# Attention with a masked softmax: the order of a kernel's start-up, and the place of the row powers in its loop

## The chip, the core and the metric

One core of a Trainium2 chip runs the kernel. The metric is the device time of one execution in microseconds; the median of three runs is given. The engines are named as in the profile: PE (matmul) with PEld (its weight loads), DVE (vector), ACT (scalar), POOL (GpSimd) and SP, which here only issues DMAs.

## The reference

6144 rows of x attend to 6144 rows of `input` through a bilinear form, under a 0/1 adjacency mask. The result is added to x and each row is normalised.

```python
anchor_adj = jnp.einsum('md,de,ne->mn', x, weight, input)   # 6144 x 6144, d = e = 128
scores = jnp.where(adj > 0, anchor_adj, NEG_PAD)
atten = jax.nn.softmax(scores / 0.07, axis=1)
y = x + atten @ input
return (y - mean(y)) / sqrt(var(y) + 1e-5)                   # by row
```

## The kernel before

**Tiling.** Rows of x go in 12 groups of 512 (4 tiles of 128), the 6144 keys in 3 thirds of 2048. A group with a third is a unit: 36 units. A unit is 16 steps, in each of which PE makes one 128x512 block of scores (`scores_of`, three matmuls, lines 411 to 413, since each operand is kept as a high and a low f16 part) and one block of the product with the values (`product`, lines 429 to 431). There are 576 steps in all.

**One order for all engines.** Every engine walks the same step number t from -20 to the end, in an order written by hand; semaphores tie them. Scores run 20 steps ahead: at step t PE makes the scores number c = t + 20, two of which (a pair) fill one of two PSUM buffers S. DVE takes a pair at even t (`add_mask`, line 621: mask added, running maximum), and PE may write the next pair but one only when that is done: the even score of step t waits for DVE's `add_mask` of step t - 2. ACT makes the exponentials (line 489). Half of the tiles are transposed by PE (`turn_p`, line 388) and split in high and low by ACT and DVE (lines 502, 646); the other half are split in rows (lines 512, 656) and transposed by a DMA that SP issues (`turn_rows`, line 241). The product of step t is number t - 3, and the first of four waits for that DMA.

**POOL** makes the masks, two instructions for each half tile (lines 287, 289), up to eight half tiles ahead. Before each second half it waits for DVE's rows of an earlier chunk (`row_low_ready`, line 656).

**Keys at the start.** The keys come in 12 chunks of 512. Each is split (`v_high_part` on ACT, line 463; `v_low_part` on DVE, line 595), turned by PE in eight transposes (`turn_k`, line 376) and copied to `kT` by DVE (chunks 0 and 2, line 600) or ACT (line 467). Chunks 0 to 3 (K_EARLY) are turned ahead of the loop, chunk 4 on at every fourth step from t = -20 (`late_k_at`). Turned blocks of all kinds share three PSUM banks in the order of the list `turns`.

**Row powers.** For each group of rows DVE finds a power of two per row of x (`row_powers`, lines 580 to 584) and from it two scales (`row_scales`, lines 589 and 590), six instructions. POOL then scales x (`even_rows`, line 297), PE transposes it (`turn_x`, step 48g - 31) and multiplies by the weight (step 48g - 23). For group g the row powers stand at step 48g - 51, and POOL's part ahead of its tile 12g - 4.

**The end of a group.** When the last third of a group has been multiplied, DVE has more to do in the 16 steps after: sums at step 5 of them (lines 683 to 691), merging at 7 (line 671), the residual at 9 and 13 (line 699), and the statistics of the rows (lines 704, 705) at 10, 11, 14 and 15.

Of the kernel before, what the change touches and what calls it, by code (L numbers as in the profile page):

```python
# [32 lines left out]
def wait(eng, sem, value):  # L33
    if value > 0:
        eng.wait_ge(sem, value)


def build(nc, x, adj, inp, weight, out):
# [11 lines left out]
    GROUPS = M // (TILES * P)  # L50
# [7 lines left out]
    LEAD_IN = STEPS + 4  # L58
    KB = N // CH
    K_EARLY = 4  # L60
# [19 lines left out]
    with ctx:  # L80
# [59 lines left out]
        def o_at(t):  # L140
            return (t - 6) // STEPS - 1 if t % STEPS == 6 and 1 <= t // STEPS <= UNITS else None
# [7 lines left out]
            return g if (t + 23) % 48 == 0 and 1 <= g < GROUPS else None  # L149

        def rows_at(t):
            g = (t + 51) // 48
            return g if (t + 51) % 48 == 0 and 1 <= g < GROUPS else None

        def late_k_at(t):
            j = (t + LEAD_IN) // 4
            return K_EARLY + j if (t + LEAD_IN) % 4 == 0 and 0 <= j < KB - K_EARLY else None

        FIRST, LAST = -LEAD_IN, TURNS + 7
# [114 lines left out]
        @block.gpsimd  # L274
        def _(pool):
            steps = Steps(pool, pool_step)
            nc.gpsimd.memset(ident[:], 0.0).then_inc(zeroed, 1)
            pool.wait_ge(zeroed, 1)
            nc.gpsimd.affine_select(out=ident[:], in_=ident[:], compare_op=ALU.not_equal, fill=1.0, base=0,
                                    pattern=[[-1, P]], channel_multiplier=1).then_inc(ident_ready, 1)  # L280
            steps.done(nc.gpsimd.memset(half[:], -0.5))

            def make_mask(m):
                pool.wait_ge(adj_in[m % ADJ_RING], 16 * (m // ADJ_RING + 1))
                wait(pool, s_used, m - 2 * TILES + 1)
                half_mask = mask[:, m % (2 * TILES)]
                nc.gpsimd.tensor_scalar(half_mask, adj_sb[:, m % ADJ_RING], 1.0, 0.0, ALU.min, ALU.max).then_inc(clamped, 1)  # L287
                pool.wait_ge(clamped, m + 1)
                nc.gpsimd.tensor_scalar(half_mask, half_mask, BIG, -BIG, ALU.mult, ALU.add).then_inc(mask_ready, 1)  # L289

            def even_rows(g):
                pool.wait_ge(xres_in[g % X_RING], 16 * (g // X_RING + 1))
                pool.wait_ge(x_rec_ready, g + 1)
                if g:
                    pool.wait_ge(turned, turn_of["x", g - 1] + 1)
                for i in range(TILES):
                    last = nc.gpsimd.tensor_scalar(x_even[:, i], x_res[:, g % X_RING, i], x_rec[:, i:i + 1], 1.0,
                                                   ALU.mult, ALU.mult)
                last.then_inc(x_even_ready, 1)

            def normalize(g):
                pool.wait_ge(stats_ready, TILES * (g + 1))
                wait(pool, stored, 16 * g)
                steps.done(nc.gpsimd.tensor_scalar(rstd[:], meanvar[:, :, 1], 1.0, EPS, ALU.mult, ALU.add))
                steps.done(nc.gpsimd.tensor_tensor(rstd[:], rstd[:], half[:], ALU.pow))
                for i in range(TILES):
                    nc.gpsimd.tensor_scalar(o_sb[:, i], x_res[:, g % X_RING, i], meanvar[:, i, 0:1], rstd[:, i:i + 1],
                                            ALU.subtract, ALU.mult).then_inc(out_ready, 1)

            def root_variance(g):  # L310
                pool.wait_ge(stats_ready, TILES * (g + 1))
                steps.done(nc.gpsimd.tensor_scalar(rstd[:], meanvar[:, :, 1], 1.0, EPS, ALU.mult, ALU.add))
                nc.gpsimd.tensor_tensor(rstd[:], rstd[:], half[:], ALU.pow).then_inc(rstd_ready, 1)

            even_rows(0)
            for n in range(N_TILES):
                g, r = divmod(n, THIRDS * TILES)
                if r == 8 and g + 1 < GROUPS:
                    even_rows(g + 1)
                if r == 2 and g >= 2:  # L320
                    normalize(g - 2)
                if n == 1:
                    pool.wait_ge(v_low, K_EARLY)
                make_mask(2 * n)
                wait(pool, row_low_ready, n - 5)
                make_mask(2 * n + 1)
            normalize(GROUPS - 2)
            root_variance(GROUPS - 1)

        @block.tensor  # L330
        def _(pe):
# [8 lines left out]
            def take_bank(kind, index):  # L340
                n = turn_of[kind, index]
                if n < 3:
                    return T[n]
                was, at = turns[n - 3]
                if was == "p":
                    pe.wait_ge(low_ready, at + 1)
                elif was == "o":
                    pe.wait_ge(merged, at + 1)
                elif was == "x":
                    pe.wait_ge(xT_ready, at + 1)  # L350
                elif was == "q":
                    pe.wait_ge(qlow_set, at + 1)
                else:
                    k_is_set(pe, at)
                return T[n % 3]
# [15 lines left out]
            def turn_k(j):  # L371
                b = take_bank("k", j)[:].bitcast(f16)
                pe.wait_ge(v_low, j + 1)
                for h in range(2):
                    for i in range(CH // P):
                        last = nc.tensor.transpose(b[:, h * CH + i * P:h * CH + (i + 1) * P], v[h][:, j * CH // P + i], ident16[:])
                last.then_inc(turned, 1)

            def turn_p(part):
                C, first, at_once, D = parts[part]  # L380
                U, j = divmod(C, CHUNKS)
                b = take_bank("p", part)
                if j == 0 and first == 0:
                    pe.wait_ge(exp_done, TILES * (U + 1))
                for i in range(TILES - D):
                    for k in range(at_once):
                        at, of = (i * at_once + k) * P, j * CH + (first + k) * P
                        last = nc.tensor.transpose(b[:, at:at + P], scores[:, U % 2, D + i, of:of + P], ident[:])  # L388
                last.then_inc(turned, 1)

            def turn_back(U):
                b = take_bank("o", U)
                pe.wait_ge(oT_ready, U + 1)
                for i in range(TILES):
                    last = nc.tensor.transpose(b[:, i * P:(i + 1) * P], oT[:, i * P:(i + 1) * P], ident[:])  # L395
                last.then_inc(turned, 1)
# [41 lines left out]
            turn_magnitudes(2)  # L438
            spread_powers(2)
            pe.wait_ge(ident16_ready, 1)  # L440
            for j in range(K_EARLY):
                turn_k(j)
            for t in range(FIRST, LAST):
                if t in starts:
                    turn_p(starts[t])
                if o_at(t) is not None:
                    turn_back(o_at(t))
                if x_at(t) is not None:
                    turn_x(x_at(t))
                if q_at(t) is not None:  # L450
                    product_of_x(q_at(t))
                if late_k_at(t) is not None:
                    turn_k(late_k_at(t))
                if t + LEAD_IN < TURNS:
                    scores_of(t + LEAD_IN)
                for s in products_at(t):
                    product(s)

        @block.scalar
        def _(act):  # L460
            def v_high_part(j):
                blocks = slice(j * (CH // P), (j + 1) * (CH // P))
                nc.scalar.activation(v[0][:, blocks], v_raw[:, blocks], ACT.Copy, scale=k_scale[:]).then_inc(v_high, 1)
# [61 lines left out]
            for j in range(K_EARLY):  # L525
                v_high_part(j)
            copy_k(1)
            v_high_part(K_EARLY)
            copy_k(3)
            for t in range(FIRST, LAST):  # L530
                if t in starts:
# [21 lines left out]
        def _(dve):  # L553
# [38 lines left out]
            def v_low_part(j):  # L592
                dve.wait_ge(v_high, j + 1)
                blocks = slice(j * (CH // P), (j + 1) * (CH // P))
                nc.vector.scalar_tensor_tensor(out=v[1][:, blocks], in0=v_raw[:, blocks], scalar=k_scale[:],  # L595
                                               in1=v[0][:, blocks], op0=ALU.mult, op1=ALU.subtract).then_inc(v_low, 1)
# [138 lines left out]
            v_low_part(2)  # L735
            v_low_part(3)
            copy_k(2)
            v_low_part(K_EARLY)
            nc.vector.tensor_scalar(o_scale[:], wide[:, 1, 0:1], 2.0**-14 / PROB_SHIFT, None, ALU.mult)
            steps.done(nc.vector.tensor_scalar(e_scale[:], wide[:, 1, 0:1], wide[:, 0, 0:1], 2.0**-20 / TEMPERATURE,  # L740
                                               ALU.mult, ALU.mult))
# [1 line left out]
            for t in range(FIRST, LAST + STEPS):  # L743
# [20 lines left out]
                g = U // THIRDS if 0 <= U < UNITS and U % THIRDS == THIRDS - 1 else None  # L764
# [43 lines left out]
```

## Time and profile before

| | |
|---|---|
| median of 3 runs | 967.49 us (967.31 to 967.62) |
| profiled execution | 966.53 us, of which the profile's span is 964.7 us |
| busy, share of the span | PE 96%, DVE 91%, POOL 74%, ACT 67%, PEld 53% |

The profile shows one execution. Busy time says how long an engine had an instruction in hand; the idle time in front of an instruction is in brackets in the lists in order of time, with what ended it. An engine that is busy nearly always sets the time, unless it is late somewhere because of another: so both the total and the few stretches in which PE waits are to be read. The last matmul of a series is modelled, so the start of the next instruction tells more than a duration.

### The profile page before, as it was taken

Reading aid. Unit: us, or ns where it says so; the run is one execution under the profiler, and the core shown is the slowest. Engines: PE = TensorE matmul, PEld = TensorE weight load, DVE = VectorE, ACT = ScalarE, POOL = GpSimd, SP = SyncE. Lnnn points to the kernel's source line nnn. Section 1 sums busy time; section 2 is a strip of 40 time slices with the busy share of each in tenths; the row PEclk is TensorE's granted clock in tenths of the full one; section 3 lists DMA queues with packets and bytes.
Section 4 is the critical chain, followed back from the end, with each engine's and each line's share of the span. In section 5 each row is a group of like instructions: output and inputs, shape, how many; then the busy total and the mean of one; then the engine's idle time right before and its main releaser. Section 6 shows DMA issues by size and latency. Waiting matters only on the chain.

```text
span 964.7 us, 15722 instructions
## 1 busy us (share of the span) xinstructions
PE 924.5 (96%) x4926; PEld 508.1 (53%) x4926; DVE 875.0 (91%) x1641; ACT 650.5 (67%) x827; POOL 709.8 (74%) x699
## 2 busy tenths in 40 slices
PE   2789999999999999999999999999999999999995
PEld 1345555555555555555555555555555555555553
DVE  6898899899899899999999999989989989989985
ACT  2676766667666776766776766777666766667772
POOL 2998676976877877877787787687697687787620
PEclk9989999999999999999999999999999999999998
DMA  9699999999999999999999999999999999999953
GB/s 296 195 231 252 264 264 265 237 251 260 237 257 269 242 272 251 253 260 269 258 257 258 259 271 247 253 258 271 268 238 252 268 246 273 264 239 260 201 95 66
DMA packets 360131, 237.03 MB, mean 246 GB/s; under 512 B 304624, under 2 KB 323184, under 8 KB 360048
## 3 DMA queue, kind: packets, MB, share of 16 engines
q1 hardware_dynamic: 360048, 236.03, 101.3%
q8 instruction: 39, 0.64, 0.3%
q14 instruction: 44, 0.36, 0.1%
HBM read 157.35 MB, written 3.15 MB: 166 GB/s over the span
## 4 chain that ended last, share of the span: by engine, by line
PE 77%; DVE 13%; issue 7%; ACT 2%; DMA 0%; DVEq 0%; POOL 0%; POOLq 0%; ACTq 0%; SPq 0%
PE O L429 11%; PE O L431 11%; PE O L430 11%; PE S L411 10%; PE S L413 10%; PE S L412 10%; PE T L388 10%; DVE scores L621 5%; DVE rows L656 3%; DVE acc L671 1%; PE T L395 1%; PE T L369 1%; ACT scores L489 1%; DVE v_low L595 1%; DVE x_res L699 1%
## 5 line engine op out<-in xcount | busy, mean ns | idle before, releaser
L287 POOL TENSOR_SCALAR mask<-adj_sb 128x1024 bf16<-128x1024 int32 x288 | 327.9, 1139 | 179.5 <-DVE rows L656 152.5
L489 ACT ACTIVATE scores<-scores,nbias,e_row 128x2048 f32<-128x2048 f32 x144 | 301.6, 2094 | 149.9 <-DVE nbias L631 149.9
L289 POOL TENSOR_SCALAR mask<-mask 128x1024 bf16<-128x1024 bf16 x288 | 314.5, 1092 | 23.9
L646 DVE SCALAR_TENSOR_TENSOR pT<-T,pT 128x512 f16<-128x512 f32 x288 | 197.6, 686 | 52.5 <-ACT pT L502 47.1
L411 PE MATMUL S<-kT,qT_high 128*128 128x512 f16 x576 | 220.4, 383 | 1.9 <-DVE half_peak L621 1.8
L412 PE MATMUL S<-kT,qT_high 128*128 128x512 f16 x576 | 220.1, 382 | 0.0
L413 PE MATMUL S<-kT,qT_low 128*128 128x512 f16 x576 | 219.8, 382 | 0.0
L429 PE MATMUL O<-pT,v_high 128*128 128x512 f16 x576 | 218.3, 379 | 0.9 <-DVE pT L646 0.6
L431 PE MATMUL O<-pT,v_low 128*128 128x512 f16 x576 | 218.3, 379 | 0.0
L430 PE MATMUL O<-pT,v_high 128*128 128x512 f16 x576 | 218.3, 379 | 0.0
L502 ACT ACTIVATE pT<-T 128x512 f16<-128x512 f32 x288 | 168.3, 584 | 58.9 <-PE T L388 58.9
L656 DVE SCALAR_TENSOR_TENSOR rows<-scores,rows 128x1024 f16<-128x1024 f32 x144 | 186.0, 1292 | 0.0
L621 DVE CUSTOM_DVE_ANT_0 scores<-S,mask,half_peak 128x1024 f32<-128x1024 f32 x144 | 183.7, 1275 | 0.6 <-PE S L413 0.6
L388 PEld LDWEIGHTS T<-ident,scores 128*128 128x128 f32 x1152 | 144.1, 141 | 56.6 <-issue 1.3
L388 PE MATMUL T<-ident,scores 128*128 128x128 f32 x1152 | 173.3, 273 | 0.2 <-ACT scores L489 0.2
L512 ACT ACTIVATE rows<-scores 128x1024 f16<-128x1024 f32 x144 | 150.6, 1046 | 0.0
L621 DVE CUSTOM_DVE_ANT_0 scores<-S,mask,peak 128x1024 f32<-128x1024 f32 x96 | 122.4, 1275 | 0.4 <-PE S L413 0.4
L413 PEld LDWEIGHTS S<-kT,qT_low 128*128 128x128 f16 x576 | 56.7, 99 | 69.1 <-issue 2.0
L429 PEld LDWEIGHTS O<-pT,v_high 128*128 128x128 f16 x576 | 56.4, 98 | 68.1 <-DVE pT L646 0.8
L431 PEld LDWEIGHTS O<-pT,v_low 128*128 128x128 f16 x576 | 56.4, 98 | 68.0
L430 PEld LDWEIGHTS O<-pT,v_high 128*128 128x128 f16 x576 | 56.4, 98 | 66.9
L411 PEld LDWEIGHTS S<-kT,qT_high 128*128 128x128 f16 x576 | 56.7, 99 | 41.7 <-DVE half_peak L621 6.1
(77 smaller groups left out, 587.9 us busy)
## 6 DMA issues: line engine op xcount, KB each, us to landing
adj_sb<-in_adj_dram SPq DMA_DIRECT2D x288, 512.0 KB, 5.0
x_res<-in_x_dram SPq DMA_DIRECT2D x12, 256.0 KB, 3.4
out_dram<-o_sb SPq DMA_DIRECT2D x11, 256.0 KB, 3.3
scores<-in_L_gnn_input_dram SPq DMA_DIRECT2D x3, 768.0 KB, 7.6
pT<-rows SPq DMA_TRANSPOSE x144, 6.9
scores<-in_L_gnn_input_dram SPq DMA_DIRECT2D x1, 512.0 KB, 8.2
scores<-in_L_gnn_input_dram SPq DMA_DIRECT2D x1, 256.0 KB, 6.5
out_dram<-o_sb SPq DMA_DIRECT2D x2, 128.0 KB, 1.8
```

The lines of the kernel that those rows point to most:

```text
L287: nc.gpsimd.tensor_scalar(half_mask, adj_sb[:, m % ADJ_RING], 1.0, 0.0, ALU.min, ALU.max).then_inc(clamped, 1)
L289: nc.gpsimd.tensor_scalar(half_mask, half_mask, BIG, -BIG, ALU.mult, ALU.add).then_inc(mask_ready, 1)
L388: last = nc.tensor.transpose(b[:, at:at + P], scores[:, U % 2, D + i, of:of + P], ident[:])
L411: nc.tensor.matmul(b, qT[0][:, g % 2, rows], kT[:, 0, cols], start=True, stop=False)
L412: nc.tensor.matmul(b, qT[0][:, g % 2, rows], kT[:, 1, cols], start=False, stop=False)
L413: last = nc.tensor.matmul(b, qT[1][:, g % 2, rows], kT[:, 0, cols], start=False, stop=True)
L429: nc.tensor.matmul(O[:], v[0][:, n], high, start=(j == 0), stop=False)
L430: nc.tensor.matmul(O[:], v[0][:, n], low, start=False, stop=False)
L431: nc.tensor.matmul(O[:], v[1][:, n], high, start=False, stop=(j == STEPS - 1)).then_inc(pv_done, 1)
L489: nc.scalar.activation(p, p, ACT.Exp, bias=nbias[:, U % 2, i:i + 1], scale=e_row[:, U // THIRDS % 2, i:i + 1], accum_out=sums[:, U % 3, i: ...
L621: nc.vector.tensor_tensor_reduce(out=scores[:, U % 2, i, cols], in0=S[pair % 2][:], in1=mask[:, pair % (2 * TILES)], scale=1.0, scalar=bef ...
L656: nc.vector.scalar_tensor_tensor(out=rows[:, C % ROW_RING, 0:D, 1], in0=scores[:, U % 2, 0:D, j * CH:(j + 1) * CH], scalar=PROB_SHIFT, in1 ...
```

## The change

Three things are moved. PE makes the first pair of scores after the turns of chunks 0 and 1, and turns chunks 2 and 3 after it. Chunk 4 and all later ones are handled four steps later in the loop, on PE, ACT and DVE; the parts of chunk 4 that stood ahead of the loop are gone from there. The row powers of the next group stand 14 steps later, at step 48g - 37, and POOL's part of them three tiles later.

```diff
         def rows_at(t):
-            g = (t + 51) // 48
-            return g if (t + 51) % 48 == 0 and 1 <= g < GROUPS else None
+            g = (t + 37) // 48
+            return g if (t + 37) % 48 == 0 and 1 <= g < GROUPS else None
         def late_k_at(t):
-            j = (t + LEAD_IN) // 4
+            j = (t + LEAD_IN - 4) // 4
@@ gpsimd
-                if r == 8 and g + 1 < GROUPS:
+                if r == 11 and g + 1 < GROUPS:
                     even_rows(g + 1)
@@ tensor
-            for j in range(K_EARLY):
-                turn_k(j)
+            turn_k(0)
+            turn_k(1)
             for t in range(FIRST, LAST):
+                if t == FIRST + 2:
+                    turn_k(2)
+                    turn_k(3)
@@ scalar
             copy_k(1)
-            v_high_part(K_EARLY)
             copy_k(3)
@@ vector
             copy_k(2)
-            v_low_part(K_EARLY)
```

## Rows read from the trace of the kernel before

**Rows 1.** The page, busy time of each engine over the span.
```profile
PE 924.5 (96%) x4926; PEld 508.1 (53%) x4926; DVE 875.0 (91%) x1641; ACT 650.5 (67%) x827; POOL 709.8 (74%) x699
```

**Rows 2.** Waits of PE, whole span: us in total, times, longest.
```profile
PE S L411 <- DVE half_peak L621: 1.8, 9, 0.2
```

**Rows 3.** DVE in order of time, start-up: start us, duration us.
```profile
22.68 0.69 DVE L600 COPY kT<-T 128x1024 f16<-128x1024 f16 x1 [0.54 <-PE T L376]
...
25.23 0.69 DVE L600 COPY kT<-T 128x1024 f16<-128x1024 f16 x1 [0.53 <-PE T L376]
...
27.54 0.17 DVE L590 TENSOR_SCALAR ne_row<-e_row 128x4 f32<-128x4 f32 x1
30.33 1.23 DVE L621 CUSTOM_DVE_ANT_0 scores<-S,mask 128x1024 f32<-128x1024 f32 x1 [2.62 <-PE S L413]
...
49.17 0.68 DVE L580 TENSOR_REDUCE x_mag<-x_res 128x4 f32<-128x512 f32 x1
...
52.22 2.07 DVE L656 SCALAR_TENSOR_TENSOR rows<-scores,rows 128x1024 f16<-128x1024 f32 x1
54.21 1.27 DVE L621 CUSTOM_DVE_ANT_0 scores<-S,mask,peak 128x1024 f32<-128x1024 f32 x1
```

**Rows 4.** PE in order of time, start-up; idle before in brackets.
```profile
27.53 0.63 PE L411 MATMUL S<-kT,qT_high 128*128 128x512 f16 x1
...
30.09 0.63 PE L411 MATMUL S<-kT,qT_high 128*128 128x512 f16 x1
...
51.28 0.45 PE L411 MATMUL S<-kT,qT_high 128*128 128x512 f16 x1
...
56.99 0.38 PE L376 MATMUL T<-ident,v_high 128*128 128x128 f16 x4 [3.54 <-DVE v_low L595]
...
57.44 0.38 PE L411 MATMUL S<-kT,qT_high 128*128 128x512 f16 x1
...
62.14 0.38 PE L429 MATMUL O<-pT,v_high 128*128 128x512 f16 x1
```

**Rows 5.** Stretch: length; busy PE, PEld, DVE, ACT, POOL; granted clock, DMA, GB/s.
```profile
58.20:61.50 3.30, 3.30 (x12) 1.78 (x10) 3.30 (x6) 3.30 (x5) 3.12 (x4) 0.51 1.05 317
```

**Rows 6.** The first two transposing DMAs on SP's queue, issue time and landing.
```profile
L241 SPq DMA_TRANSPOSE pT<-rows x2: 4410/4476/4543, 51.4 to 57.0; - x2
...
DMA to landing us min/median/max: 6.4/6.8/7.2
```

**Rows 7.** DVE in order of time, around one group's statistics.
```profile
356.06 0.67 DVE L580 TENSOR_REDUCE x_mag<-x_res 128x4 f32<-128x512 f32 x1
...
357.59 1.23 DVE L656 SCALAR_TENSOR_TENSOR rows<-scores,rows 128x1024 f16<-128x1024 f32 x1
...
365.91 0.69 DVE L646 SCALAR_TENSOR_TENSOR pT<-T,pT 128x512 f16<-128x512 f32 x1 [1.03 <-ACT pT L502]
...
377.69 1.27 DVE L621 CUSTOM_DVE_ANT_0 scores<-S,mask,peak 128x1024 f32<-128x1024 f32 x1
...
380.35 1.28 DVE L621 CUSTOM_DVE_ANT_0 scores<-S,mask,half_peak 128x1024 f32<-128x1024 f32 x1
...
384.14 1.28 DVE L621 CUSTOM_DVE_ANT_0 scores<-S,mask,peak 128x1024 f32<-128x1024 f32 x1
...
391.56 0.69 DVE L646 SCALAR_TENSOR_TENSOR pT<-T,pT 128x512 f16<-128x512 f32 x1 [0.40 <-ACT pT L502]
```

**Rows 8.** PE in order of time, the same stretch.
```profile
379.03 0.39 PE L411 MATMUL S<-kT,qT_high 128*128 128x512 f16 x1 [0.20 <-DVE half_peak L621]
...
382.06 0.38 PE L411 MATMUL S<-kT,qT_high 128*128 128x512 f16 x1
...
385.74 0.38 PE L411 MATMUL S<-kT,qT_high 128*128 128x512 f16 x1
```

**Rows 9.** POOL in order of time, the same stretch.
```profile
378.97 1.04 POOL L289 TENSOR_SCALAR mask<-mask 128x1024 bf16<-128x1024 bf16 x1
```

**Rows 10.** All instructions of line 637: ns min, median, max.
```profile
L637 DVE SCALAR_TENSOR_TENSOR fall<-nbias x22: 161/402/741, 77.9 to 861.5; 128x4 f32<-128x4 f32 x22
```

## The prediction

> **What bounds the kernel now.** I read the page first: PE is busy 924.5 of 964.7 us, DVE 875.0 [rows 1]. Then PE's waits: after the start-up PE waits only nine times, 0.2 us each, for DVE's `add_mask` [rows 2]. From about 62 us on the kernel is PE's stream of matmuls and nothing else. So a change can gain only in the start-up, and can lose anywhere that PE is made to wait. The lists in order of time then give both places. In the start-up DVE holds PE back: PE stood idle for 3.54 us before it turned a chunk at 56.99 us (step 0), and had idle gaps before [rows 4]. In the loop I looked at one of the stretches in which PE waits 0.2 us, the end of a group: DVE's idle time ends at 365.91 and the next idle comes at 391.56 [rows 7]. DVE works through those 25 us without a pause, and PE takes its first score of a step at 379.03 the moment `add_mask` is done [rows 8].
>
> **The start-up, part by part.** *The first pair.* Two scores took 2.56 us (27.53 to 30.09) [rows 4]. Chunk 0's copy ends at 23.37 [rows 3], so they can start there and be done at about 25.95. Chunk 2's turn then follows them. It ended before its copy at 25.23 [rows 3]; a turn takes about 0.85 us at this pace (an estimate: eight steps of a quarter of a score's 0.43 us), so it started near 24.2 and now starts 1.8 us later. DVE's copy and the constants behind it move by 1.8 us. The last of them ended at 27.71 [rows 3]. Between that copy and them lay chunk 4's low part, which leaves; I take 0.7 us of the 1.8 us there for it. They now end at 28.8, and `add_mask` of the first pair, which waited for PE until 30.33 [rows 3], starts there: 1.4 us earlier. Bounds: 0, if a late copy eats it, and 2 us.
>
> *The later chunks.* DVE does each low part at t = -18, -14, ... before and after; only the chunk number differs, and in the steps below 0 there are five either way. Nothing changes there. The last one, chunk 11, moves into the filled stretch: PE's turn costs it 0.45 us (56.99 to 57.44) [rows 4]. Its copy is needed three steps later, and its low part on DVE stands directly ahead of the moved row powers of group 1.
>
> *Row powers of group 1.* They take DVE from 49.17 to 52.22, 3.05 us [rows 3], in front of `add_mask` at 54.21. Without them that `add_mask` needs pair 8, whose last matmul ended as the next one started at 51.28 [rows 4]: it starts at about 51.45, so 2.75 us are won, not 3.05. They come back at step 11, behind chunk 11's low part, where DVE has some slack: 0 to 1.5 us of wait on PE, I take 0.4.
>
> *What caps it.* The earlier end of the idle gap, 1.4 + 2.75 = 4.15 us, would let PE reach its first product, at 62.14 [rows 4], at 58.0, and earlier still if the stretch at half clock behind the 3.54 us gap (58.2 to 61.5, granted clock 0.51 [rows 5], so the 1.2 GHz level and 1.65 us lost) goes with the gap. But this product needs the first transposing DMA. SP issues it at 51.4, behind loads that wait for POOL's masks, which the change doesn't hasten, and it lands 6.4 to 7.2 us later [rows 6], at 57.8 to 58.6. So the gain at this point is 3.5 to 4.3 us; I take 3.9. Net of chunk 11's turn and the 0.4: **3.1 us won**, bounds 0 and 4.3.
>
> **The loop.** For g = 2 to 11 the row powers move from step 48g - 51 (step 13 of a unit in which DVE has little else) to 48g - 37. That is step 11 of the unit after a group's last third, in the midst of the residual and the statistics. There are ten such places (g = 1 has no finished group before it). Six instructions take 1.53 us there (356.06 to 357.59) [rows 7]. At the old place nothing is won: DVE's idle of 1.03 us at 365.91 had absorbed them before the busy stretch began [rows 7], and PE had no wait.
> At the new place they stand ahead of the `add_mask` that starts at 380.35 [rows 7]. PE's answer to `add_mask` comes 1.34 us after its start (377.69 to 379.03) [rows 7, 8]. So that one frees PE at 381.69, and PE needed it at 382.06 [rows 8]: a slack of 0.37 us. PE then waits 1.53 - 0.37 = 1.16 us. The next, 384.14 + 1.34 = 385.48 against 385.74 [rows 7, 8], has 0.26: PE's total delay becomes 1.53 - 0.26 = 1.27 us. After that DVE has slack again (idle at 391.56 [rows 7]) and loses no more, but PE has nothing in which to make up its delay. So 1.27 us for each group.
> *POOL.* It ends its masks at 380.01 [rows 9] and then must wait for the new row powers, about 1.3 us, so it is quiet while they run and they should keep their 1.53 us. Its `even_rows` and the mask behind them then move to about 381.4 to 385.1, beside DVE's fall, residual and rows of step 13. Line 637 takes 161 ns at least, 402 in the median, 741 at most [rows 10]: such an instruction is held up while POOL has one in hand, for at most one of POOL's (1.04 us [rows 9]). I add 0.3 us, bounds 0 and 1.04. POOL itself and `turn_x` are not late: masks are made up to eight half tiles ahead, and x is turned six steps after the row powers.
> The Trainium skill bears on this: "GPSIMD Engine Reference", section 8 (Key points), says that POOL shares its SBUF interfaces with DVE and contends with DVE instructions that have two SBUF inputs. By that rule each of the three kinds at step 13 could be held up, which at one POOL instruction for a group would make the sum 7.4 us higher. The spread of line 637 agrees with it [rows 10].
> The loop thus costs 10 x (1.27 + 0.3) = **15.7 us**.
>
> **Sum.** Profiled execution 966.53 (span 964.7 and 1.8 around it) + 15.7 - 3.1 = 979.1. The median of the runs is 0.96 above that execution: 980.1. I say 980.
>
> **Rivals.**
> - *Forecast, chance 0.68*: as above. Own range: from 10 x 1.16 - 4.3 = +7.3 (974.8) to 10 x 1.8 - 0 = +18 (985.5).
> - *POOL in the way at every group, 0.10*: each time one whole mask instruction, 1.27 + 1.04 = 2.3 us, +23 - 3.1: 987.5, at most 990.5. For it: the order fall, residual, rows meets the shifted mask. Against: 0.3 us in the median of such a wait.
> - *The clock falls, 0.07*: the new gaps bring PE to its 1.2 GHz level, as behind the 3.54 us gap, where it cost 1.65 us [rows 4, 5]. Ten times 1.65 on top: 996.5. Against: these gaps are 1.2 us and at once followed by full work. The Trainium skill, "TensorE: Matmul & The Clock Gate", section HAM oscillation, warns that idle gaps within a loop can throttle PE again and again; the trace has that only behind longer gaps [rows 4, 5].
> - *Faster, 0.10*: DVE's stretch takes the row powers without PE noticing, because the order of its waits has play that the list hides, such as `add_mask` starting earlier against PE than in the one group I read. Then only the start-up counts: 967.5 - 3.1 = 964.4. It decides where the cost falls below 0.3 us for a group (3.1 / 10). Against: PE already waits 0.2 us there, and the slacks are 0.37 and 0.26.
> - *No change, 0.05*: play in half of the groups or a smaller start-up gain and loss cancel: 967.5 or so.
>
> A measurement of this kernel tells 0.2% (1.9 us) from no change. Slower by more 0.85, within it 0.05, faster by more 0.10. The range 972.5 to 993 holds the forecast's own range and the POOL rival and leaves out clock, no change and faster.
>
> **What would show it.** In the profile of the changed kernel: the first `add_mask` near 29 us; the gap before step 0's turn below 1.5 us and the first product near 58.3; from about 150 us on, ten times, waits of PE line 411 for DVE line 621 of about 1.2 us in place of the nine of 0.2, directly behind lines 580 to 590; PE's busy time unchanged, its granted clock 1.00 in the loop. I am wrong if those waits stay at 0.2 us, if PE's clock falls behind them, or if the start-up gives nothing.

## The result and the profile after

The changed kernel takes 977.2 us (median of 6 runs, 976.3 to 977.94), beside 967.56 for the kernel before (6 runs, 966.97 to 969.36). The ratio is 1.0096, with a 95% interval of 1.0083 to 1.0109: about 1% slower. The profiled execution took 977.2 us, its span is 975.4 us, so 10.7 us above that of before. The prediction said 980.0 with a range of 972.5 to 993.

The page shows PE no busier than before, in a longer span [rows 1]:

```profile
PE 922.8 (95%) x4926; PEld 506.4 (52%) x4926; DVE 873.5 (90%) x1641; ACT 652.0 (67%) x827; POOL 705.7 (72%) x699
```

So the time went into waits of PE. Its list of waits for the whole span (us in total, times, longest) answers to [rows 2]. Lines of the changed kernel from DVE's part on are two higher than before, so its line 623 is `add_mask`:

```profile
PE T L376 <- DVE v_low L597: 10.1, 6, 2.5
PE S L411 <- DVE half_peak L623: 7.3, 10, 0.7
PE S L411 <- DVE peak L623: 6.9, 11, 0.8
...
PE O L429 <- issue: 2.0, 1, 2.0
```

The nine waits of 0.2 us for `add_mask` have become 21, 14.2 us in sum. One of the eleven for `peak` is in the start-up, the others come in ten pairs. The third kind, 2.0 us in front of a product, is new too and belongs to the start-up. PE's last waits, of 0.3 to 0.8 us for DVE and ACT in the last 40 us, are the same in both kernels.

**The start-up.** DVE in order of time, as in [rows 3] (start, duration):

```profile
27.09 0.69 DVE L602 COPY kT<-T 128x1024 f16<-128x1024 f16 x1 [2.37 <-PE T L376]
...
29.15 1.21 DVE L623 CUSTOM_DVE_ANT_0 scores<-S,mask 128x1024 f32<-128x1024 f32 x1
...
47.71 1.73 DVE L658 SCALAR_TENSOR_TENSOR rows<-scores,rows 128x1024 f16<-128x1024 f32 x1
49.37 1.27 DVE L623 CUSTOM_DVE_ANT_0 scores<-S,mask,peak 128x1024 f32<-128x1024 f32 x1
...
72.92 0.67 DVE L582 TENSOR_REDUCE x_mag<-x_res 128x4 f32<-128x512 f32 x1
...
75.74 0.97 DVE L592 TENSOR_SCALAR ne_row<-e_row 128x4 f32<-128x4 f32 x1
76.61 1.27 DVE L623 CUSTOM_DVE_ANT_0 scores<-S,mask,half_peak 128x1024 f32<-128x1024 f32 x1
```

The first `add_mask` starts at 29.15 where it was 30.33. The rows and `add_mask` of steps -3 and -2 follow at 47.71 and 49.37 without the row powers. Those now run from 72.92 to 76.61, 3.7 us, in front of another `add_mask`. PE in the same stretch, as in [rows 4]:

```profile
23.45 0.61 PE L411 MATMUL S<-kT,qT_high 128*128 128x512 f16 x1
...
27.84 0.39 PE L411 MATMUL S<-kT,qT_high 128*128 128x512 f16 x1
...
52.16 0.38 PE L376 MATMUL T<-ident,v_high 128*128 128x128 f16 x4 [0.55 <-DVE v_low L597]
...
57.78 0.38 PE L429 MATMUL O<-pT,v_high 128*128 128x512 f16 x1 [1.99 <-issue]
...
77.95 0.39 PE L411 MATMUL S<-kT,qT_high 128*128 128x512 f16 x1 [0.78 <-DVE peak L623]
...
79.90 0.38 PE L429 MATMUL O<-pT,v_high 128*128 128x512 f16 x1
```

The first pair of scores starts at 23.45. The gap before step 0's turn has shrunk from 3.54 to 0.55 us. PE then runs into a gap of 1.99 us before the first product at 57.78, which was at 62.14. What it waits for shows in the transposing DMAs, as in [rows 6]: the first is issued at 51.9 and lands 5.8 us later, 57.7.

```profile
L241 SPq DMA_TRANSPOSE pT<-rows x2: 3752/3925/4098, 51.9 to 57.6; - x2
...
DMA to landing us min/median/max: 5.8/6.0/6.2
```

Behind this gap the clock is again near its lower level of 1.2 GHz for one stretch (length; busy PE, PEld, DVE, ACT, POOL; granted clock 0.52, DMA, GB/s), as in [rows 5]:

```profile
58.00:61.50 3.50, 3.50 (x18) 2.42 (x17) 2.60 (x6) 2.32 (x3) 3.26 (x4) 0.52 1.09 283
```

So of the 4.36 us won at the first product, 1.66 go at once (the second product is 2.70 us ahead: 61.62 against 64.32 in the trace before). The turn of chunk 11 takes 0.44, and around the wait at 77.95 another 0.96 go. The product at 79.90 was at 81.20 before: 1.3 us are left.

**The loop.** The group shown in [rows 7] and [rows 8], in the changed kernel. DVE:

```profile
370.88 0.15 DVE L685 SCALAR_TENSOR_TENSOR total<-total,shrink 128x4 f32<-128x4 f32 x1
...
371.48 0.23 DVE L693 TENSOR_SCALAR rtotal<-rtotal,o_scale 128x4 f32<-128x4 f32 x1
...
379.18 1.28 DVE L623 CUSTOM_DVE_ANT_0 scores<-S,mask,peak 128x1024 f32<-128x1024 f32 x1
...
381.40 0.67 DVE L582 TENSOR_REDUCE x_mag<-x_res 128x4 f32<-128x512 f32 x1
...
383.42 1.28 DVE L623 CUSTOM_DVE_ANT_0 scores<-S,mask,half_peak 128x1024 f32<-128x1024 f32 x1
...
385.47 0.95 DVE L639 SCALAR_TENSOR_TENSOR fall<-nbias 128x4 f32<-128x4 f32 x1
...
388.01 1.27 DVE L623 CUSTOM_DVE_ANT_0 scores<-S,mask,peak 128x1024 f32<-128x1024 f32 x1
```

PE:

```profile
380.97 0.38 PE L411 MATMUL S<-kT,qT_high 128*128 128x512 f16 x1
...
384.77 0.39 PE L411 MATMUL S<-kT,qT_high 128*128 128x512 f16 x1 [0.61 <-DVE peak L623]
...
389.35 0.39 PE L411 MATMUL S<-kT,qT_high 128*128 128x512 f16 x1 [0.73 <-DVE half_peak L623]
```

POOL, which waits for the row powers before 382.85 and makes a mask from 384.24 on:

```profile
382.85 1.43 POOL L297 TENSOR_SCALAR x_even<-x_res,x_rec 128x128 f32<-128x128 f32 x4 [1.33 <-issue]
384.24 1.04 POOL L287 TENSOR_SCALAR mask<-adj_sb 128x1024 bf16<-128x1024 int32 x1
385.37 1.05 POOL L289 TENSOR_SCALAR mask<-mask 128x1024 bf16<-128x1024 bf16 x1
```

The row powers start at 381.40 and hold back the `add_mask` that now starts at 383.42. PE waits 0.61 us for it, and 0.73 us for the next one. Between them DVE's fall (385.47) took 0.95 us in place of 0.16: it ended at 386.42, together with the mask instruction that POOL had started at 385.37. But PE's wait of 0.20 us [rows 8] is gone: at 380.97 it finds its buffer free, 0.45 us early. The reason is further up. In the kernel before, DVE's sums met POOL's masks; DVE first, POOL second:

```profile
368.44 0.65 DVE L683 SCALAR_TENSOR_TENSOR total<-total,shrink 128x4 f32<-128x4 f32 x1
...
369.53 0.69 DVE L691 TENSOR_SCALAR rtotal<-rtotal,o_scale 128x4 f32<-128x4 f32 x1
```

```profile
361.16 1.41 POOL L297 TENSOR_SCALAR x_even<-x_res,x_rec 128x128 f32<-128x128 f32 x4
...
369.16 1.04 POOL L289 TENSOR_SCALAR mask<-mask 128x1024 bf16<-128x1024 bf16 x1
```

`even_rows` at 361.16 stood ahead of these masks, one of which ran from 369.16, so that line 691 took 0.69 us; line 683 met the mask before it. In the changed kernel the same two instructions take 0.15 and 0.23 us (370.88, 371.48), since POOL has no mask in hand there. Which of the moved parts set them free is taken up under "POOL's part alone". Of the three places in this stretch where DVE gained or lost time, the prediction had two.

### The profile page after: what moved, and what is told of

It is laid out like the page before. It is cut to its first block, busy times and chain, and to the rows that moved or that the text cites. A ratio compares the mean times of both kernels' runs of the same rounds, so it can differ in the third digit from the quotient of the medians.

```text
span 975.4 us, 15722 instructions
## 1 busy us (share of the span) xinstructions
PE 922.8 (95%) x4926; PEld 506.4 (52%) x4926; DVE 873.5 (90%) x1641; ACT 652.0 (67%) x827; POOL 705.7 (72%) x699
## 4 chain that ended last, share of the span: by engine, by line
PE 68%; DVE 18%; issue 10%; ACT 2%; POOL 0%; DMA 0%; DVEq 0%; POOLq 0%; ACTq 0%; SPq 0%
PE O L429 9%; PE O L431 9%; PE O L430 9%; PE S L411 9%; PE T L388 9%; PE S L412 9%; PE S L413 9%; DVE scores L623 6%; DVE rows L658 3%; DVE x_res L701 1%; PE T L395 1%; PE T L369 1%; DVE pT L648 1%; DVE acc L673 1%; ACT scores L492 1%
## 5 line engine op out<-in xcount | busy, mean ns | idle before, releaser
L287 POOL TENSOR_SCALAR mask<-adj_sb 128x1024 bf16<-128x1024 int32 x288 | 309.6, 1075 | 181.9 <-DVE rows L658 155.8
L289 POOL TENSOR_SCALAR mask<-mask 128x1024 bf16<-128x1024 bf16 x288 | 319.4, 1109 | 23.8
L658 DVE SCALAR_TENSOR_TENSOR rows<-scores,rows 128x1024 f16<-128x1024 f32 x144 | 190.2, 1321 | 0.0
L388 PEld LDWEIGHTS T<-ident,scores 128*128 128x128 f32 x1152 | 144.1, 141 | 57.7 <-issue 2.6
```

Of the source, the lines that this page charges most:

```text
L658: nc.vector.scalar_tensor_tensor(out=rows[:, C % ROW_RING, 0:D, 1], in0=scores[:, U % 2, 0:D, j * CH:(j + 1) * CH], scalar=PROB_SHIFT, in1 ...
```

## Experiments

Each kernel was timed in several rounds beside the kernel before on the same chip. In the first two sets the latter had a median of 966.03, in the last 966.62, and 967.56 beside the changed kernel. Medians of different sets can therefore be compared only to about 1.5 us; where less matters, the profiles or kernels of one set are used. A profile is of one execution, and those of one kernel lie up to 2.4 us apart.

### One half at a time

*The start-up edits alone*: row powers and POOL's part as before. To keep the last low part ordered ahead of the pair that overwrites it, one wait is added:

```diff
-            g = (t + 37) // 48
-            return g if (t + 37) % 48 == 0 and 1 <= g < GROUPS else None
+            g = (t + 51) // 48
+            return g if (t + 51) % 48 == 0 and 1 <= g < GROUPS else None
...
-                if r == 11 and g + 1 < GROUPS:
+                if r == 8 and g + 1 < GROUPS:
...
+                if pair == 15:
+                    dve.wait_ge(v_low, KB)
```

> Start-up edits alone (first pair of scores early, later key chunks four steps on); row powers and POOL's part of them stay where they were. One more wait of DVE on its own last low part stands ahead of the pair that overwrites it. Theory A (the loop's loss comes from the row powers alone; in the start-up DVE's chain sets PE, and the row powers of group 1 still take 3.05 us of it): the first add_mask starts near 29.15 as in the changed kernel, the gap of 3.5 us before step 0's turn and the slow stretch behind it stay, the first product comes 1.2 us earlier than before (near 60.9), chunk 11's turn gives 0.45 back, the loop has its nine waits of 0.2 us: about 966.8 us, 0.8 under the kernel before. Rival B (moving the key chunks into the filled steps is what costs in the loop): 972 or more, with waits of PE on add_mask over 0.5 us.

Measured: 965.93 us (11 runs), ratio 0.9997 (0.9988 to 1.0006). The gap before step 0's turn stayed at 3.5 us and the nine waits of 0.2 us were all that the loop had. Theory A holds for the loop. The gain of 0.8 us is not resolved: the profiled execution was the quickest of the 11, 1.9 us shorter in span than before, with its first product at 59.37 and not near 60.9, while the medians differ by 0.1.

*The row powers alone*, in the kernel before:

```diff
-            g = (t + 51) // 48
-            return g if (t + 51) % 48 == 0 and 1 <= g < GROUPS else None
+            g = (t + 37) // 48
+            return g if (t + 37) % 48 == 0 and 1 <= g < GROUPS else None
...
-                if r == 8 and g + 1 < GROUPS:
+                if r == 11 and g + 1 < GROUPS:
```

> The kernel before with only the row powers 14 steps later and POOL's part three tiles later. Theory A: the loop shows the same ten pairs of waits (0.61 and 0.73 us) as the changed kernel, 1.19 us for each group, +12; the start-up gains 2.75 us or up to the cap of the first transposing DMA at step 3: about -3; about 976.5 us (975 to 979). Rival B: most of the loss needs the later key chunks: 970 or less.

Measured: 977.1 us (4 runs), ratio 1.011 (1.0096 to 1.0123), with the ten pairs of waits. The whole loss is in this half. Line 683, which took 0.65 us in the kernel before, takes 0.15 here too:

```profile
371.01 0.15 DVE L683 SCALAR_TENSOR_TENSOR total<-total,shrink 128x4 f32<-128x4 f32 x1
```

*Only group 1's row powers moved*, all else as in the changed kernel:

```diff
-            g = (t + 37) // 48
-            return g if (t + 37) % 48 == 0 and 1 <= g < GROUPS else None
+            if t == 11:
+                return 1
+            g = (t + 51) // 48
+            return g if (t + 51) % 48 == 0 and 2 <= g < GROUPS else None
...
-                if r == 11 and g + 1 < GROUPS:
+                if r == (8 if g else 11) and g + 1 < GROUPS:
```

> The changed kernel, but only group 1's row powers are moved (step 11); from group 2 on they stand at their old step 48g - 51, and POOL's part of them too. Theory A: the start-up is that of the changed kernel (first product near 57.8, 1.3 us ahead of the kernel before from step 11 on), the loop is that of the kernel before: 966.2 us, with nine waits of 0.2 us. Rival B: the loss stays in part, 970 or more.

Measured: 965.3 us (11 runs), ratio 0.9987 (0.9979 to 0.9996); nine waits of 0.2 us. So the start-up as changed is worth 0.7 us by the medians and 1.3 by the ratio (0.4 to 2.0 by its interval). Moving the row powers of groups 2 to 11 as well costs 10.5 us by the two ratios (1.0096 and 0.9987), 11.8 by the two profiled spans (975.4 and 963.6).

### What a microsecond of DVE costs at the new place

```diff
+                steps.done(nc.vector.tensor_reduce(x_mag[:], x_res[:, g % X_RING], AX.X, ALU.max, apply_absolute_value=True))
                 steps.done(nc.vector.tensor_reduce(x_mag[:], x_res[:, g % X_RING], AX.X, ALU.max, apply_absolute_value=True))
```

> The changed kernel with the first instruction of the row powers (line 582, 0.67 us on DVE, 0.7 with its gap) done twice; the result is the same. Theory A (at the new place DVE's every instruction in front of add_mask is paid by PE in full, since PE already waits there twice in a group): the two waits of 0.61 and 0.73 us grow by 0.7 us in sum, 10 times 0.7 on top: about 984 us. Rival F (PE's waits have play, or come from POOL's order and not from DVE's load): under 980.5.

Measured: 984.29 us (4 runs), ratio 1.0188 (1.0174 to 1.0202). PE's waits in this kernel (line numbers one higher):

```profile
PE S L411 <- DVE peak L624: 13.3, 10, 1.3
...
PE S L411 <- DVE half_peak L624: 7.1, 10, 0.7
```

The first wait of each pair grew from 0.61 to 1.32 us (in the group shown above), so by 7.1 us in ten groups; the second stayed at 0.7. The medians are 7.1 us apart too, the spans 6.4, the ratios 8.9. PE pays for the added DVE instruction in full.

### POOL's part alone

The kernel before, with `even_rows` three tiles later and the row powers where they were:

```diff
-                if r == 8 and g + 1 < GROUPS:
+                if r == 11 and g + 1 < GROUPS:
```

> The kernel before, but POOL's even_rows stands three tiles later; DVE's row powers stay at 48g - 51. Theory C (POOL's even_rows at the old place pushed its masks into DVE's sums at step 5, which cost DVE 0.5 us in line 683 and 0.46 in line 691, and this made PE's nine waits of 0.2 us): those lines fall to 0.15 and 0.23 us as in the changed kernel, the nine waits vanish, about 1.8 us are won: 965.7. Rival D (the earlier, longer row powers upstream set the waits, not POOL): the waits stay and the time is 967.5. Rival E: the later even_rows collides with DVE elsewhere and PE waits more: over 968.

Measured: 968.23 us (11 runs), ratio 1.0018 (1.0009 to 1.0027). E came true, and C in half. The list of all instructions of line 691 (ns min, median, max) shows it set free, but line 683, in the group shown, took 0.76 us and not 0.15:

```profile
L691 DVE TENSOR_SCALAR rtotal<-rtotal,o_scale x11: 229/229/231, 141.0 to 899.9; 128x4 f32<-128x4 f32 x11
```

```profile
367.60 0.76 DVE L683 SCALAR_TENSOR_TENSOR total<-total,shrink 128x4 f32<-128x4 f32 x1
```

So `even_rows` had held up line 691. Line 683 is free only where the row powers have left their old place as well, as in the kernel of the row powers alone. The traces suggest how: POOL's masks wait for DVE's rows, which stand behind the row powers. The run of four mask instructions ahead of the sums began 3.66 us before line 683 in this kernel and 4.94 us before it in the changed one, where its last mask was done by then. No run moves the row powers and leaves `even_rows`.

The waits of 0.20 us are gone where they were. But the displaced masks now meet the residual: POOL's instruction at 381.45, DVE's pair at 381.30 (1.39 us in place of 0.60), and PE behind it:

```profile
381.45 1.11 POOL L289 TENSOR_SCALAR mask<-mask 128x1024 bf16<-128x1024 bf16 x1
```

```profile
381.30 1.39 DVE L699 SCALAR_TENSOR_TENSOR x_res<-acc,rtotal,x_res 128x128 f32<-128x128 f32 x2
```

```profile
385.09 0.39 PE L411 MATMUL S<-kT,qT_high 128*128 128x512 f16 x1 [0.37 <-DVE half_peak L621]
```

Nine waits of 0.37 us in place of nine of 0.2: where POOL's 1.4 us of `even_rows` stand has a say in which DVE instruction is held up.

### POOL busy beside the row powers

The changed kernel, with POOL making one more half mask first:

```diff
-                if r == 11 and g + 1 < GROUPS:
-                    even_rows(g + 1)
                 if r == 2 and g >= 2:
                     normalize(g - 2)
                 if n == 1:
                     pool.wait_ge(v_low, K_EARLY)
                 make_mask(2 * n)
+                if r == 11 and g + 1 < GROUPS:
+                    even_rows(g + 1)
```

> The changed kernel, but POOL makes one more half mask before it waits for the row powers, so that it is busy while DVE does them. Theory P (DVE's small instructions wait for POOL's current one): the six instructions take 2.5 to 3.6 us instead of 1.55, as those of group 1 did beside the masks; the fall behind them drops from 0.95 to 0.16 us; PE's waits sum to 1.6 to 2.6 us a group instead of 1.34: 980 to 990. Rival (their length doesn't depend on POOL): the row powers keep 1.55 us, the fall drops: 970 to 975.

Measured: 979.41 us (4 runs), ratio 1.0134 (1.012 to 1.0148). DVE in the group shown:

```profile
381.18 0.67 DVE L582 TENSOR_REDUCE x_mag<-x_res 128x4 f32<-128x512 f32 x1
381.88 0.55 DVE L583 TENSOR_SCALAR x_mag<-x_mag 128x4 f32<-128x4 f32 x1
...
382.67 0.90 DVE L586 TENSOR_SCALAR x_rec<-x_pow 128x4 int32<-128x4 int32 x1
...
383.80 0.29 DVE L706 BATCH_NORM_STATS2 bn<-x_res 128x6 f32<-128x128 f32 x1
...
386.32 0.16 DVE L639 SCALAR_TENSOR_TENSOR fall<-nbias 128x4 f32<-128x4 f32 x1
```

From 381.18 to 383.80 the six instructions take 2.62 us instead of 1.55, as two of them end only with POOL's mask instructions (at 382.4 and 383.6), and the fall is back at 0.16. PE waits once, 1.68 us, instead of 1.34 in two. The theory's range of 980 to 990 was missed by 0.6 us at its near end; the lengths are as it said.

### Another place for the row powers

As the kernel with only group 1 moved, but from group 2 on at step 48g - 55:

```diff
-            g = (t + 51) // 48
-            return g if (t + 51) % 48 == 0 and 2 <= g < GROUPS else None
+            g = (t + 55) // 48
+            return g if (t + 55) % 48 == 0 and 2 <= g < GROUPS else None
...
-                if r == (8 if g else 11) and g + 1 < GROUPS:
+                if r == (7 if g else 11) and g + 1 < GROUPS:
```

> As the kernel with only group 1's row powers moved, but from group 2 on the row powers stand at step 48g - 55 and POOL's even_rows one tile earlier than before (tile 12g - 5). Theory C2 (where POOL's even_rows stands decides which two-input instructions of DVE in the busy stretch meet a mask instruction: at tile 12g - 4 the sums of lines 683 and 691, at 12g - 1 the fall and the residual): at 12g - 5 POOL has caught up before the sums, line 691 falls from 0.69 to 0.23 us, the residual keeps 0.6, the nine waits vanish or halve: 0.9 to 1.8 us under the kernel that only moved group 1, about 964. Rival: a new collision takes their place, same as that kernel or more, 965.3 and up.

Measured: 970.9 us (5 runs), ratio 1.0048 (1.0034 to 1.0062): my expectation was wrong. PE in two stretches, this kernel's line 413 being the first matmul of a score:

```profile
355.05 0.39 PE L413 MATMUL S<-kT,qT_high 128*128 128x512 f16 x1 [0.64 <-DVE half_peak L625]
...
380.05 0.39 PE L413 MATMUL S<-kT,qT_high 128*128 128x512 f16 x1 [0.17 <-DVE half_peak L625]
```

The wait of 0.2 us at the group's end is still there (380.05), and one of 0.64 us has come, behind the row powers at their new place. Nineteen such waits sum to 7.5 us. Line 691 fell to 0.23 us as expected, but line 683 rose from 0.65 to 0.94. The step is four before the old one, behind the sums and the merging that each unit has at steps 5 and 7. I had looked only at the unit at the group's end.

### The first transposing DMAs

The changed kernel, with three DMAs one tile earlier in SP's order:

```diff
-                if n >= 8:
-                    turn_rows(n - 8)
+                if 7 <= n <= 9:
+                    turn_rows(n - 7)
+                if n >= 11:
+                    turn_rows(n - 8)
```

> The changed kernel, but SP issues the first three transposing DMAs one tile earlier in its order. Theory G (in the start-up the first product of the changed kernel waits 2 us for the first of these DMAs, and the slow stretch from 58 to 61.5 us follows from that gap): the first product comes near 55.8, no half clock after it, and of the 3.7 us that this is worth at most 1.5 us are kept, because DVE has only 0.9 and 0.4 us of idle time before the add_mask of step 12: 975.7 to 976.5. Rival H (the wait was for DVE's split and not for the DMA): no change, 977.2, first product still near 57.8.

Measured: 975.77 us (4 runs), ratio 1.01 (1.0086 to 1.0114). That is 1.4 us under the changed kernel by the medians, but no less by the ratios, so I go by the profiles: from step 14 on its products are 2.65 us ahead of the kernel before, those of the changed kernel 1.3, a gain of 1.35 us in one execution of each. PE's only waits between 52.5 and 82 us, and the stretch that had been slow:

```profile
57.62 0.38 PE L378 MATMUL T<-ident,v_high 128*128 128x128 f16 x4 [0.95 <-DVE v_low L599]
...
76.60 0.39 PE L413 MATMUL S<-kT,qT_high 128*128 128x512 f16 x1 [1.76 <-DVE peak L625]
```

```profile
57.70:61.50 3.80, 3.80 (x26) 2.21 (x26) 3.80 (x6) 3.62 (x5) 3.56 (x4) 1.00 0.97 270
```

The granted clock stays at 1.00 here. But it did so too in the kernels with the doubled instruction and with one more half mask, behind gaps of 2.04 and 2.00 us at the same place; in these and in this one it had been at 0.50 from 48 to 50 us instead, where the changed kernel had 1.00. So this run does not show that closing the gap kept the clock up. The first product is 6.7 us ahead of the kernel before, but 4.1 of that are given back by step 14: 0.95 and 1.76 us in waits for DVE, the latter instead of 0.78, 0.44 for chunk 11's turn, the rest in gaps too small for the list. So in the changed kernel the first DMA set the first product, and DVE's load of steps 4 to 12, row powers included, what was left of it at step 14.

The same edit on the kernel with the row powers at 48g - 55:

> The kernel with the row powers at 48g - 55 and even_rows at tile 12g - 5, with the three early transposing DMAs as well. Theory G: 0.7 to 1.5 us less than that kernel without them, about 963; the first product near 55.8 and no wait for a transposing DMA at the third chunk. Rival: the start-up is bound by DVE, no gain.

Measured: 970.15 us (5 runs), ratio 1.0039 (1.0027 to 1.0052): 0.75 us less, at the lower end. The first product came at 54.55 (near 55.8 was expected); the total of 963 was missed because the kernel under it had lost in the loop, as told above. And on the kernel with only group 1 moved:

> The kernel that moves only group 1's row powers, with the first three transposing DMAs issued one tile earlier. Theory G (as in the changed kernel, where the same edit gave 1.4 us): the first product near 55, no half clock behind it, the wait before step 14's scores grows to about 1.8 us; 963.9, 1.4 us less than the 965.3 without it. Rival: under 0.5 us less.

Measured: 964.19 us (7 runs), ratio 0.9974 (0.9962 to 0.9985): 1.1 us less than the 965.3 of the earlier set, between the two guesses and nearer to the theory's 1.4 (1.3 us by the ratios).

### A version that beats both

On top of that, `even_rows` behind the busy stretch, and the turn of x two steps later:

```diff
-            g = (t + 31) // 48
-            return g if (t + 31) % 48 == 0 and 1 <= g < GROUPS else None
+            g = (t + 29) // 48
+            return g if (t + 29) % 48 == 0 and 1 <= g < GROUPS else None
...
-                if r == (8 if g else 11) and g + 1 < GROUPS:
-                    even_rows(g + 1)
+                if n == 11:
+                    even_rows(1)
+                if r == 0 and g >= 2:
+                    even_rows(g)
```

> That kernel, and from group 2 on POOL's even_rows stands at tile 12g, behind the masks of the busy stretch, with the turn of x two steps later. Theory C3 (the nine waits of 0.2 us come from masks that even_rows displaces into DVE's two-input instructions; moved to tile 12g - 1 it displaced others): with no even_rows ahead of the sums and none ahead of the residual, line 691 takes 0.23, the residual's pair 0.6, and the nine waits vanish: 1.8 us less than the kernel before this one, about 962. Rival: x is scaled too late, PE waits for line 297 or its copies by 0.5 us or more in each group: no gain or a loss.

Measured: 962.02 us (5 runs), ratio 0.9951 (0.9938 to 0.9963). One wait of PE for `add_mask` is left, that of the start-up (the kernel's line 417 is the first matmul of a score):

```profile
PE S L417 <- DVE peak L629: 1.8, 1, 1.8
```

The nine waits, 1.8 us in sum, are gone, and the median is 2.2 us lower. Line 691 takes 0.23 us and the residual's pair 0.61, as expected; line 683 still takes 0.85. `even_rows` and the turn of x were moved together and not tried apart. It is the quickest of all, 4.6 us under the kernel before.

## Why the prediction was right, and where it was not

**What bounds the kernel**: right. PE's busy time did not change; the whole difference is waits.

**The loop: place and mechanism right, size 12.0 instead of 15.7 us.** Row powers took 1.55 us where 1.53 was said, PE waits directly behind them, ten times, and pays for DVE's time one to one (984.29 with one instruction doubled). The term of 0.3 us for POOL was too small: the fall lost 0.79 us, within the bounds of 0 and 1.04. The row that it was taken from [rows 10] holds 22 of the line's 24 instructions; the median of all 24 is 0.22 us, and in the group read it took 0.16. The step that failed is "at the old place nothing is won". DVE's idle time at 365.91 was read as proof that the old row powers left no trace behind it. But with `even_rows` and the row powers at their old places POOL's masks met lines 683 and 691. These two instructions lost 0.50 and 0.46 us, in a stretch where DVE's time is PE's. The change freed this, so PE reached the new row powers with a slack of 0.45 where it had waited 0.20. The kernel that moves POOL's part alone shows that line 691 was held up by `even_rows`; beside the kernel that moves the row powers too, it shows that line 683 needed both gone. The two errors work against each other. With the measured terms the prediction's own sum for a group is 1.55 for the row powers less 0.26 of slack, plus 0.79 for the fall, less 0.96 for the two lines, 1.12 us. PE's waits in the group shown rose from 0.20 to 0.61 + 0.73 = 1.34, by 1.14. With the first group, which had no wait before, ten times 1.34 less nine times 0.20 is 11.6 us. The products shift by 12.0 us between 140 and 862 us (from 1.3 ahead to 10.7 behind).

**The start-up: 1.3 instead of 3.1 us.** The first `add_mask` at 29.15 (predicted 28.8), the gap of 0.55 (below 1.5), and the cap by the first DMA all came as said; the first product came at 57.78 (58.3). So 4.4 us were won there, where 3.9 was taken, and chunk 11's turn cost its 0.45. The miss is in what comes behind. The sum had no loss behind the new gap, but the DMA's gap of 1.99 us was followed by 1.66 us lost at the lower clock. And group 1's row powers at step 11 took 3.7 us, not 1.53, with POOL making masks all the while, so 0.96 us went around step 14, 0.78 of it in one wait, where I had taken 0.4. The two losses do not simply add up: in the kernel with only group 1 moved the clock stayed at 1.00 at that place, PE waited 1.05 us for a DMA and 0.65 for `add_mask` instead, and the product of step 14 came at 78.68, beside 78.61 in the changed kernel. It is DVE that sets PE there.

**DVE beside POOL.** The Trainium skill, "GPSIMD Engine Reference", section 8 (Key points), names contention of POOL with DVE instructions in a two-port mode or with two SBUF inputs. The runs agree: the fall 0.16 to 0.95, the residual's pair 0.60 to 1.39, line 691 0.23 to 0.69, while `add_mask` (the form that takes up a running maximum) and line 646, which both take one input from PSUM, kept 1.28 and 0.69 us in all kernels. Line 691 has one tensor as input, in SBUF; whether it ran in a two-port mode no run shows. Of the three kinds at step 13 only the fall was held up in the changed kernel: the residual's pair took 0.60 us and the rows 1.21, so the 7.4 us more did not come.

**The rivals.** The clock did not fall behind waits of 0.6 and 0.7 us in the loop, nor behind the 1.7 us of the kernel with one more half mask: it is 1.00 from 100 to 900 us in both. "Faster" failed by 12 us of real waits. "POOL in the way at every group" was nearly true for the fall, but at 0.79 us and beside the gain that it did not have. "No change" is ruled out by the interval of the ratio, 1.0083 to 1.0109.

**Open**: behind which gap the clock falls. The length does not settle it. At 57.6 to 58.6 us it fell behind gaps of 1.99 us (the changed kernel), 1.98 (row powers at 48g - 55) and 2.44 (the row powers alone). It stayed at 1.00 there behind 2.00 (one more half mask), 2.04 (doubled instruction) and 2.54 us (only group 1 moved). All six have a gap of 2.46 or 2.47 us before a turn at 46.3 to 46.9 as well. The three that kept the clock at 58 us had been at 0.50 behind that one, from 48 to 50 us, and the three that lost it at 58 us had 1.00 there. So each fell once, at one gap or the other; what chooses was not tried. Executions of one kernel differ by up to 2.4 us, of which such a stretch may be a part.

## What to carry to other kernels

Before an instruction is moved off a crowded place, look at what stands at its new one. An engine that is 91% busy on average may have stretches of 25 us without a pause, and there its time can be the critical engine's time, microsecond for microsecond. Move what each helper engine does for that step on its own as well: here the row powers belonged at their old place and POOL's part 16 steps later, which with the later turn of x brought the last 2.2 us. What is useful once in the start-up should be done once, not for every group.

## What the runs showed that was not expected

DVE's instructions of 0.15 to 0.35 us can take 0.9 us when POOL has an instruction of 1.04 us in hand, and six of them in a row took 1.55 us with POOL waiting for them, 2.62 in the same place with POOL making masks, and 3.69 in the start-up beside masks. Where POOL waited for DVE, the DVE instructions were quick: POOL's wait for the row powers in the changed kernel was worth about 1 us for each group to DVE (2.62 against 1.55), of which the fall gave 0.79 back.
